# Softmax sums taken with the row maxima, and folded into the shift of the scores

**Trace summary.** One profiled execution on the slowest core, in us unless ns is written; L12 is line 12 of the kernel. 1 busy time (PEld: TensorE's weight loads), 2 busy tenths in 40 slices (PEclk: granted clock), 3 DMA queues, 4 the chain that ended last, 5 costly groups with the idle time before them and its releaser, 6 DMA issues.

```text
span 2354.5 us, 37111 instructions
## 1 busy us (share of the span) xinstructions
PE 2085.5 (89%) x10028; PEld 1172.8 (50%) x10028; DVE 1700.7 (72%) x3401; ACT 1104.9 (47%) x2100; POOL 761.7 (32%) x1188
## 2 busy tenths in 40 slices
PE   4899999999999999999999999999999999983770
PEld 1555554555555455555555554555554555531560
DVE  4475787878787877878787878778787878774670
ACT  3254554546464545555454645455554545351100
POOL 1010424142332424242423323242423232234377
PEclk7899999999999999999999999999999999997655
DMA  3423241414132322314141423223241414120022
GB/s 126 99 66 84 62 106 42 122 33 100 45 96 67 90 77 72 95 47 114 37 102 39 99 62 94 73 72 95 51 111 46 101 35 102 38 61 14 6 2 2
DMA packets 105913, 164.06 MB, mean 70 GB/s; under 512 B 37777, under 2 KB 40721, under 8 KB 101649
## 3 DMA queue, kind: packets, MB, share of 16 engines
q1 hardware_dynamic: 94480, 157.99, 26.4%
q0 software_dynamic: 11264, 4.46, 1.9%
HBM read 26.82 MB, written 33.82 MB: 26 GB/s over the span
## 4 chain that ended last, share of the span: by engine, by line
PE 58%; DVE 13%; issue 10%; ACT 7%; SPq 6%; POOL 3%; DMA 2%; DVEq 0%; ACTq 0%; POOLq 0%
PE ps_u L538 12%; PE ps_u L589 9%; PE ps_t L618 8%; PE ps_v L631 8%; PE ps_s L635 6%; PE ps_m L610 6%; DVE recip L1029 4%; DVE row_max L1022 3%; POOL out_h L1257 3%; SPq L467 3%; SPq L464 2%; PE ps_u L570 2%; DMA k_stack<-k_stack 2%; ACT prob L814 2%; PE ps_u L574 1%
## 5 line engine op out<-in xcount | busy, mean ns | idle before, releaser
L814 ACT ACTIVATE prob<-ps_t 128x512 f32<-128x512 f32 x1024 | 583.5, 599 | 766.1 <-PE ps_t L618 764.7
L1022 DVE TENSOR_REDUCE row_max<-ps_m 128x1 f32<-128x512 f32 x1024 | 684.8, 680 | 198.9 <-PE ps_m L610 188.6
L610 PE MATMUL ps_m<-k_stack,q_stack 96*128 96x512 f32 x1024 | 449.6, 439 | 63.4 <-DVE row_max L1022 54.4
L618 PE MATMUL ps_t<-q_stack,k_stack 98*128 98x512 f32 x1024 | 483.5, 473 | 2.2 <-ACT prob L814 2.0
L618 PEld LDWEIGHTS ps_t<-q_stack,k_stack 98*128 98x128 f32 x1024 | 192.6, 189 | 283.7 <-issue 231.3
L1029 DVE RECIPROCAL recip<-recip 128x128 f32<-128x128 f32 x256 | 239.0, 940 | 73.2 <-ACT attn_t L776 62.1
L631 PE MATMUL ps_v<-prob,v 128*32 128x512 f32 x2048 | 284.1, 616 | 0.7 <-ACT attn_t L776 0.7
L610 PEld LDWEIGHTS ps_m<-k_stack,q_stack 96*128 96x128 f32 x1024 | 194.0, 189 | 172.3 <-DVE row_max L1022 114.6
L1226 POOL TENSOR_TENSOR xf<-xf,onehot 128x512 f32<-128x512 f32 x64 | 69.1, 1080 | 636.2 <-DVE tile_idx L957 636.2
L635 PE MATMUL ps_s<-prob,ones 128*32 128x512 f32 x2048 | 273.5, 595 | 0.0
L589 PE MATMUL ps_u<-wo,attn_t 128*128 128x512 f32 x512 | 253.5, 600 | 16.5 <-DVE attn_t L1033 15.6
(11 more groups left out here) (193 smaller groups left out, 3410.5 us busy)
## 6 DMA issues: line engine op xcount, KB each, us to landing
q_stack<-qk_hi SPq DMA_DIRECT2D x256, 64.0 KB, 2.0
q_stack<-qk_lo SPq DMA_DIRECT2D x256, 64.0 KB, 2.0
q_stack<-q_stack SPq DMA_DIRECT2D x64, 256.0 KB, 3.3
k_stack<-qk_hi SPq DMA_DIRECT2D x256, 64.0 KB, 2.0
k_stack<-qk_lo SPq DMA_DIRECT2D x256, 64.0 KB, 2.0
k_stack<-k_stack SPq DMA_DIRECT2D x64, 256.0 KB, 3.3
back_h<-out_h SPq DMA_DIRECT2D x64, 256.0 KB, 3.5
out_h<-back_h SPq DMA_DIRECT2D x64, 256.0 KB, 3.1
```

The costliest lines, as they stand in the source:

```text
L610: mm(ps_m[:, s % 2, :], q_stack[0:SCORE_ROWS, mg, i, qt * P:(qt + 1) * P], k_stack[0:SCORE_ROWS, mg, i, :], start=True, stop=True).then_in ...
L618: mm(ps_t[:, i % 2, :], k_stack[0:SHIFT_ROWS, g, i, kt * P:(kt + 1) * P], q_stack[0:SHIFT_ROWS, g, i, :], start=True, stop=True).then_inc( ...
L814: a(prob[:, i, :], ps_t[:, i % 2, :], ACT.Exp, scale=float(DH) ** -0.5).then_inc(prob_ready, 1)
L1022: vec.reduce_max(row_max[:, mg % 2, k:k + 1], ps_m[:, k % 2, :], X_AXIS).then_inc(max_ready, 1)
```

**Old kernel.**

| | before |
|---|---|
| time, median of 3 runs | 2360.15 us |
| span of the profiled execution | 2354.5 us |
| TensorE (PE) busy | 2085.5 us, 89% |
| VectorE (DVE) busy | 1700.7 us, 72% |
| ScalarE (ACT) busy | 1104.9 us, 47% |
| GpSimd (POOL) busy | 761.7 us, 32% |
| ones-products, PE | 2048 records, 273.5 us |
| reciprocals of the sums, DVE | 256, 239.0 us |
| row maxima, DVE | 1024, 684.8 us |
| chain that ended last | PE 58%, DVE 13%, issue 10%, ACT 7% |

**Task.**

```python
h = tok(x)                                    # (16, 512, 512)
z = layernorm(h)
q, k, v = z @ Wq.T + bq, z @ Wk.T + bk, z @ Wv.T + bv      # 16 heads of 32
scores  = einsum('bhqd,bhkd->bhqk', q, k) / 32 ** 0.5
weights = softmax(scores, axis=-1)
attn    = einsum('bhqk,bhkd->bhqd', weights, v)
h = h + attn.reshape(16, 512, 512) @ Wout.T + bout
h = h + ffn(layernorm(h))                     # spline layer, routing by signs
```

**Patch.** The max pass also gives the sums. After VectorE's maximum (now negated in the same instruction) ScalarE takes the exponential of the score tile in place in PSUM, with the negated maximum as bias, and its accumulator gives the row sum. After a group's 16 tiles ScalarE takes the logarithm of the sums, and VectorE subtracts it from the negated maximum; that difference is what is transposed and stored as the two more rows of Q. The exponentials of the second pass so come out normalised: the ones-products, their copy, the reciprocals and the multiplication go. `ps_m` gets the freed bank as a third one, the maxima lie one step earlier in the list, and the factor 32^-0.5 goes into Wq and bq. An M step's sum is taken on ScalarE at the M step after it, and the last one at the end of the slot.

```diff
-MAX_STEPS = [[(1, s) for s in range(3, 6)], [(1, s) for s in range(6, 11)], [(1, s) for s in range(11, 16)],
-             [(2, s) for s in range(0, 3)]]
+MAX_STEPS = [[(1, s) for s in range(4, 9)], [(1, s) for s in range(9, 14)], [(1, s) for s in range(14, 16)],
+             [(2, s) for s in range(0, 4)]]
+M_BANKS = 3
...
-        slots.append((steps, [("PV",), ("SUM",)]))
+        slots.append((steps, [("PV",)]))
...
# TensorE
-                            wait(pe, max_ready, 64 * mn + 16 * mg + s - 1)
-                            mm(ps_m[:, s % 2, :], q_stack[0:SCORE_ROWS, mg, i, qt * P:(qt + 1) * P],
+                            at = GROUP_ROWS * mg + s
+                            wait(pe, exp_sum_ready, 64 * mn + (at - M_BANKS + 1 if at >= M_BANKS else 0))
+                            mm(ps_m[:, at % M_BANKS, :], q_stack[0:SCORE_ROWS, mg, i, qt * P:(qt + 1) * P],
...
-                        elif step[0] == "SUM" and present(b):
-                            for i in range(HG):
-                                last = mm(ps_s[DH * i:DH * (i + 1), :], ones[:, 0:DH], prob[:, i, :],
                                           start=(kt == 0), stop=(kt == KT - 1))
...
# ScalarE
-            def raw(n, g):
+            def attn_out(n, g):
...
-                a(recip[:, :], ps_s[:, :], ACT.Copy)
                 wait(act, out_mm, R * n)
-                a(attn_t[:, g, :], ps_v[:, :], ACT.Copy).then_inc(raw_ready, 1)
+                a(attn_t[:, g, :], ps_v[:, :], ACT.Copy).then_inc(attn_ready, 1)
+
+            def row_sum(n, g, s):
+                at = GROUP_ROWS * g + s
+                act.wait_ge(max_ready, 64 * n + at + 1)
+                bank = ps_m[:, at % M_BANKS, :]
+                a(bank, bank, ACT.Exp, bias=minus_max[:, g % 2, s:s + 1],
+                  accum_out=exp_sum[:, g % 2, s:s + 1]).then_inc(exp_sum_ready, 1)
+
+            def log_sum(n, g):
+                act.wait_ge(exp_sum_ready, 64 * n + 16 * g + 16)
+                wait(act, shift_ready, 3 * (G * n + g))
+                a(ln_sum[:, :], exp_sum[:, g % 2, :], ACT.Ln).then_inc(ln_ready, 1)
...
+                        if step[0] == "M":
+                            mn, mg = next_group(b, t // KT, step[1])
+                            if late is not None:
+                                row_sum(*late)
+                            late = (mn, mg, step[2]) if present(mn) else None
...
-                            a(prob[:, i, :], ps_t[:, i % 2, :], ACT.Exp, scale=float(DH) ** -0.5).then_inc(prob_ready, 1)
+                            a(prob[:, i, :], ps_t[:, i % 2, :], ACT.Exp).then_inc(prob_ready, 1)
...
+                    if late is not None and (late[2] == GROUP_ROWS - 1 or t == SLOTS - 1):
+                        row_sum(*late)
+                        if late[2] == GROUP_ROWS - 1:
+                            log_sum(*late[:2])
+                        late = None
...
# VectorE
+            def log_sum_exp(n, g):
+                group = G * n + g
+                dve.wait_ge(ln_ready, group + 1)
+                wait(dve, shift_mm, group)
+                vec.tensor_tensor(minus_lse[:, :], minus_max[:, g % 2, :], ln_sum[:, :], ALU.subtract).then_inc(shift_ready, 1)
+                vec.tensor_tensor(shift[:, 0:GROUP_ROWS], minus_max[:, g % 2, :], ln_sum[:, :], ALU.subtract).then_inc(shift_ready, 1)
+                dve.wait_ge(shift_ready, 3 * group + 2)
+                vec.tensor_tensor(shift[:, GROUP_ROWS:2 * GROUP_ROWS], minus_lse[:, :], shift[:, 0:GROUP_ROWS].bitcast(F32),
+                                  ALU.subtract).then_inc(shift_ready, 1)
...
-                                vec.reduce_max(row_max[:, mg % 2, k:k + 1], ps_m[:, k % 2, :], X_AXIS).then_inc(max_ready, 1)
+                                vec.tensor_reduce(minus_max[:, mg % 2, k:k + 1], ps_m[:, (GROUP_ROWS * mg + k) % M_BANKS, :], X_AXIS,
+                                                  ALU.max, negate=True).then_inc(max_ready, 1)
...
-                                vec.reciprocal(recip[:, cols], recip[:, cols]).then_inc(recip_ready, 1)
...
-                                    vec.tensor_tensor(attn_t[:, ag, :], attn_t[:, ag, :], recip[:, :], ALU.mult).then_inc(attn_ready, 1)
```

More of the change, by code:

```diff
@@ L50 @@
 BIG = 1e30
+SCORE_SCALE = float(np.float32(DH ** -0.5))
 SCORE_ROWS = 3 * DH
@@ L75 @@
 PARTS = {"Q": KT, "K": KT, "V": KT, "O": KT, "C": 3}
-MAX_STEPS = [[(1, s) for s in range(3, 6)], [(1, s) for s in range(6, 11)], [(1, s) for s in range(11, 16)],
-             [(2, s) for s in range(0, 3)]]
+MAX_STEPS = [[(1, s) for s in range(4, 9)], [(1, s) for s in range(9, 14)], [(1, s) for s in range(14, 16)],
+             [(2, s) for s in range(0, 4)]]
+M_BANKS = 3
+GROUP_ROWS = HG * KT
 LN2_SLOT = [2, 4]
@@ L223, in build @@
         sel_stat = sb("sel_stat", [P, 4, KT])
-        row_max = sb("row_max", [P, 2, HG * KT])
+        minus_max = sb("minus_max", [P, 2, HG * KT])
+        exp_sum = sb("exp_sum", [P, 2, HG * KT])
+        ln_sum = sb("ln_sum", [P, HG * KT])
+        minus_lse = sb("minus_lse", [P, HG * KT])
         shift = sb("shift", [P, 2 * HG * KT], F32R)
@@ L291, in build @@
         ps_t = ps("ps_t", [P, 2, T])
-        ps_m = ps("ps_m", [P, 2, T])
+        ps_m = ps("ps_m", [P, M_BANKS, T])
         ps_u = ps("ps_u", [P, 2, T])
         ps_v = ps("ps_v", [P, T])
-        ps_s = ps("ps_s", [P, T])
         front_in = sem("front_in")
@@ L343, in build @@
         attn_mm = sem("attn_mm")
-        raw_ready = sem("raw_ready")
-        recip_ready = sem("recip_ready")
+        exp_sum_ready = sem("exp_sum_ready")
+        ln_ready = sem("ln_ready")
         attn_ready = sem("attn_ready")
@@ L562, in unit @@
                     elif name[:2] == "MT":
-                        pe.wait_ge(shift_ready, 2 * (G * n + j) + 2)
+                        pe.wait_ge(shift_ready, 3 * (G * n + j) + 3)
                     wait_bank(pe, b, name)
@@ L625, in batch @@
                             if kt == 0:
-                                wait(pe, raw_ready, G * b + g)
+                                wait(pe, attn_ready, G * b + g)
                             for i in range(HG):
@@ L630, in batch @@
                                 pe.wait_ge(prob_ready, 64 * b + 4 * t + i + 1)
-                                mm(ps_v[DH * i:DH * (i + 1), :], v[:, kt, DH * hh:DH * (hh + 1)], prob[:, i, :],
-                                   start=(kt == 0), stop=(kt == KT - 1))
-                        elif step[0] == "SUM" and present(b):
-                            for i in range(HG):
-                                last = mm(ps_s[DH * i:DH * (i + 1), :], ones[:, 0:DH], prob[:, i, :],
+                                last = mm(ps_v[DH * i:DH * (i + 1), :], v[:, kt, DH * hh:DH * (hh + 1)], prob[:, i, :],
                                           start=(kt == 0), stop=(kt == KT - 1))
@@ L675, in rows_of @@
                     k = 3 * (n * R + r)
-                    bank = (ps_s, ps_v)[n // AHEAD % 2]
+                    bank = (ps_m[:, 2, :], ps_v)[n // AHEAD % 2]
                     last = mm(bank[:, k:k + 3], onehot_t(n, r), table[:, 256:259], start=True, stop=True)
@@ L683, in _ @@
             for n in range(B):
-                pair = (ps_t, ps_m)[n % 2]
+                pair = (ps_t, ps_m[:, 0:2, :])[n % 2]
                 if n >= 2:
@@ L702, in prepare @@
                 act.wait_ge(weight_in, 16 * 4)
-                for src, dst in ((prob, wq), (v, wk), (attn_t, wv)):
-                    a(dst[0][:, :, :], src[:, :, :], ACT.Copy).then_inc(weight_hi, 1)
+                for src, dst, by in ((prob, wq, SCORE_SCALE), (v, wk, 1.0), (attn_t, wv, 1.0)):
+                    a(dst[0][:, :, :], src[:, :, :], ACT.Copy, scale=by).then_inc(weight_hi, 1)
                 act.wait_ge(const_in, 16 * CONST_LOADS)
@@ L772, in raw @@
                 act.wait_ge(attn_mm, 16 * n + 4 * g + 4)
-                wait(act, attn_ready, G * n + g)
-                a(recip[:, :], ps_s[:, :], ACT.Copy)
                 wait(act, out_mm, R * n)
-                a(attn_t[:, g, :], ps_v[:, :], ACT.Copy).then_inc(raw_ready, 1)
+                a(attn_t[:, g, :], ps_v[:, :], ACT.Copy).then_inc(attn_ready, 1)
[9 more added lines that the diff above has]
+                a(ln_sum[:, :], exp_sum[:, g % 2, :], ACT.Ln).then_inc(ln_ready, 1)
             def stages(b, t):
@@ L808, in batch @@
                     for step in SLOT_STEPS[t]:
-                        if step[0] == "S" and present(b):
+                        if step[0] == "M":
[3 more added lines that the diff above has]
+                            late = (mn, mg, step[2]) if present(mn) else None
+                        elif step[0] == "S" and present(b):
                             i = step[1]
@@ L817, in batch @@
                         if step == ("S", 1) and t % KT == 0:
-                            raw(*group_before(b, t // KT))
+                            attn_out(*group_before(b, t // KT))
```

(35 more changed lines are left out.)

**Forecast.** ScalarE was to become the pace: 129 us of work a batch plus 8 us of waits, 137 against 130. Sixteen batches give 16 x 7 = 112 us more, about 2,470 us, range 2,360 to 2,570.

**Outcome.** The edit cost 7.8% of the run time.

The changed kernel takes 2539.49 us (median of 4 runs, 2538.83 to 2547.09) against 2357.26 us before: 1.0778 times as long, 95% interval 1.0753 to 1.0803. That is 182 us slower.

A forecast was written before the change was run, and what follows sets the result against it.

The forecast's parts named there:

- The direction: Whole kernel: slower by over 0.3%, given a chance of 0.81; faster by over 0.3% had 0.14.
- the table swaps: ScalarE's logarithms: each needs its own table and the next exponential the old one back, 8 loads or 10.3 us a batch.
- 129 us of work: ScalarE, per batch: 68 + 52 - 2 + 1 + 10 = 129 us, which makes it the pace.
- 8 us of waits: Added to ScalarE's work per batch, since slots with output products stay long on TensorE while ScalarE has little to do.
- the saving on TensorE: Slot ends on TensorE: ones-products go, 0.97 us in each of 16 slots, 15.5 us a batch, leaving about 108.
- Nothing that goes from VectorE: VectorE loses the reciprocals and the multiplication by them; none of it was taken as pacing.
- The exponentials were put at 0.81 us each: ScalarE's max pass: 64 exponentials a batch with running sum, 599 ns plus 212 for the accumulator read, 52 us.
- The strongest way to the other side: ScalarE's tables: one serves logarithm and exponential, 119 us of work, 127 with waits, about 2,310 us; chance one in eight.

**Why the prediction was right, and which terms were wrong.**

The forecast was slower, at 2,470 us in a range of 2,360 to 2,570; the kernel took 2,539 us. The direction, the table swaps and the range held. Of the sum, which gave ScalarE 129 us of work and 8 us of waits a batch, both were mis-sized, and so was the saving on TensorE that made ScalarE the pace in it.

The main cause stands in this account, which goes from the kernel before to the changed one by runs that each add one thing. The kernel before without its ones-products, reciprocals and multiplication took 2230 us: the removal is worth -127 us. With the rest of the change, but no row-sum exponentials and no table swaps, it took 2236 us, +6 us, within the scatter of single runs. With the 1024 row-sum exponentials on ScalarE and one table it took 2405 us, +169 us. The changed kernel as it is, with table swaps as well (each of the 64 logarithms loads its own function table, and the next exponential the old one back), took 2539 us, +135 us. That these steps add up to the measured 182 us proves nothing, since each starts where the one before ends, and the order matters: taken the other way round, swaps first, they cost 103 us (2339 us) and the exponentials 200. **The change loses because ScalarE's row sums and table swaps take 304 us in the order that TensorE waits on, while the work they replace gave back 127 us.**

- *What goes from TensorE was put at 15.5 us a batch, 248 us in all, leaving it 108 a batch and ScalarE the pace.* With the sums taken out and nothing in their place, the kernel won 127 us. A run is cut into 256 slots, and the end of each became shorter by 0.86 us and not by 0.97: 220 us. But TensorE did not keep that: its other products took some 46 us more of its busy time, as the granted clock fell from 0.99 to 0.96 (300 to 2000 us), and its idle time grew by 47 us in waits that it used to arrive late for. In the changed kernel TensorE is busy 123 us a batch, as before, and not 108.
- *Nothing that goes from VectorE was taken to set the pace.* The profile of the kernel before has its reciprocals at 4% of the chain that ended last, so that was not safe to assume. They were taken out together with the ones-products, and what they gave back by themselves is not known.
- *The exponentials were put at 0.81 us each, 52 us of ScalarE a batch.* ScalarE's busy time grew by 645.6 us over 1024 of them, 0.63 us each or 40 us a batch: the 0.67 us of the exponential and the 0.22 us of the read of its running sum overlap each other and their neighbours. ScalarE's work came to 117 us a batch and not to 129.
- *8 us of waits a batch were added to ScalarE's work.* It was 25 (142 less 117). This was the weakest step: it took ScalarE for the one pace. By the traces the pace changes from slot to slot, with ScalarE full and TensorE idle in slots with a selection and normalisations, and the reverse in slots with output products; the busier of the two, added up slot by slot, has 139 of the 142 us. What was too much in work (12 us) and too little in waits (17 us) nearly made up for each other, and only by that luck did 137 us a batch come close to 142.
- *Each logarithm was expected to bring two loads of 1283 ns, its own table and the old one back.* It did, 128 more in the run. They cost 135 us of their 164 us with the exponentials beside them, and 2339 - 2236 = 103 us without. The Trainium skill, page "ScalarE: Activation LUTs", section "Rules for kernel authors", advises one shared set where exp and ln are both needed; with that set loaded once by hand, the kernel came down from 2539 to 2405 us.
- *The strongest way to the other side was that one table would serve both, at about 2,310 us: 119 us of work on ScalarE and 8 of waits.* With one table loaded by hand the kernel took 2405 us, 1.0197 times the kernel before (1.0170 to 1.0223), so the change is slower with or without the swaps. That rival was wrong by the same two terms: ScalarE had 107 us of work a batch, and 26 us of waits.
- *The clock was not in the sum.* TensorE was busy 2087.5 us after and 2085.5 before, although 2048 of 10028 records had gone; the granted clock fell from 0.99 to 0.90. By the clock records TensorE was busy 510 us at half clock, 137 before; half of the difference, 187 us, is an estimate of what its products lost, nearly all of the 220 us that the slot ends had freed. Not all of that need be time of the kernel, since ScalarE is the busier of the two in 92 of 192 slots counted: nine products in each group that nobody reads, put where TensorE waits so that its clock stays full behind the logarithms, took 43 us off the changed kernel (2496.5 us). What the clock costs elsewhere in it was not measured by itself; these 43 us lie within the account's terms and don't come on top.

**What to carry to other kernels.**

Where engines walk one list in order and stay close to each other in it, add up the fullest engine slot by slot, not over the batch (139 us against 123 a batch here, with 142 measured). That count is from the trace after; made ahead, from the rows of the kernel before with the freed and added work put into its slots, it would have come to about 127 by my estimate, because the half clock is not in it. Work moved to an engine that is idle half the time still cost about a quarter of its duration (169 us for 646 us of ScalarE). A freed microsecond on the pacing engine is not a microsecond of the kernel: look for the next wait and for the granted clock in the stretch. Here 127 us came back of the 248 that were forecast. Before a new function goes into a ScalarE stream, look whether the tables it brings swap with those in use, and load one set that serves both.

**What was not expected of the hardware.**

- An exponential with a running sum leaves two records, itself (673 ns) and a read of the accumulator (218 ns), but together they added only 0.63 us to ScalarE's busy time, less than the first record alone, because neighbours overlap. The Trainium skill, page "ScalarE: Activation LUTs", section "What ACT_TABLE_LOAD costs", tells of an overlap of about 93 ns between ACTIVATEs back to back; in the timeline the read starts 0.07 us before its exponential ends (1195.76 + 0.64 against 1196.33), and the next activation 0.09 us before the read's end (1196.33 + 0.19 against 1196.43).
- Taking work from TensorE lowered its granted clock (300 to 2000 us): 0.99 before, 0.96 with the sums only taken out, 0.90 with the whole change, in which it also waits more for ScalarE, and 0.95 when products that nobody reads were put into those waits.
